# Graph attention with routed feed-forward: bucket-end fills on two queues, one-hots by scalars, chunk loads one chunk ahead, 110 batches in place of 112

### What is the reference?

```python
def gnn(x, edge_index, edge_attr, ...):          # x is layer-normalised first
    qkv = x @ Wqkv + bqkv                        # q, k: 16 heads of 8; v: 16 heads of 16
    s, t = edge_index                            # sources and destinations, 50000 each
    qe = q[s] * SCALE + (edge_attr @ Wq_rpe + bq_rpe)
    ke = k[t] + (edge_attr @ Wk_rpe + bk_rpe)
    compat = einsum('ehd,ehd->eh', qe, ke)
    attn = segment_softmax(compat, s)            # per source node and head
    return segment_sum(v[t] * attn, s)           # (3125, 256)

x = x + gnn(layernorm(x), (src, dst), edge_attr)
x = x + ffn(layernorm(x))                        # routed: only the top 1561 nodes are changed
```

### What was edited?

Four things are changed. (1) The 25 writes of empty pairs are split: 5 are issued by SyncE and 5 by ScalarE in the block of `order_edges`, and 15 by SyncE in the block of `place_edges`; GpSimd waits for all 25 as before. (2) The one-hots of the low seven bits in `place_edges`, one DVE instruction on 128x1024 bf16 elements, become 8 `tensor_scalar` instructions of 128x128, which read a float32 row and a float32 scalar per partition; a conversion `low_f` is added. (3) The load of the records of chunk n now waits for the scores of chunk n-3, whose place in the ring it takes, and no longer for those of chunk n-2; it stands ahead of the query loads of chunk n-1. (4) Batches are counted from the number of tiles that can hold an edge: 110, not 112. The last chunk has two batches.

```diff
+        def fill_ends(eng, engine, which):
+            pairs_v = records.rearrange("(t p r) w -> t p (r w)", p=16, r=PAIR // 16)
+            _, pairs = nc.values_load_multi_w_load_instructions(
+                last_pair_i[0:1, which.start:which.stop], engines=[engine], min_val=0, max_val=NT // 2 - 1,
...
+            for pair in pairs:
+                eng.dma_start(pairs_v[bass.ds(pair, 1)].rearrange("a p f -> p (a f)"), pairs_v[NT // 2 - 1]).then_inc(prefilled, 16)
@@ order_edges, SyncE
                 sp.wait_ge(prefilled, 16 * 4)
                 sp.wait_ge(pair_step, 2)
-                for first_bucket in range(0, NB, 5):
...
-                    for pair in pairs:
-                        sp.dma_start(pairs_v[bass.ds(pair, 1)].rearrange("a p f -> p (a f)"),
-                                     pairs_v[NT // 2 - 1]).then_inc(prefilled, 16)
+                fill_ends(sp, SP_ENGINE, range(0, 5))
@@ order_edges, ScalarE
+                act.wait_ge(prefilled, 16 * 4)
+                act.wait_ge(pair_step, 2)
+                fill_ends(act, ACT_ENGINE, range(5, 10))
@@ order_edges, VectorE
+                nc.vector.tensor_copy(low_f[:], low_i[:])
@@ place_edges, SyncE
+            for first_bucket in range(10, NB, 5):
+                fill_ends(sp, SP_ENGINE, range(first_bucket, first_bucket + 5))
             steps(sp, step)
@@ place_edges, VectorE
-                nc.vector.tensor_tensor(low_hot[:, u], iota_b[0:EP, None, 0:BN].broadcast_to([EP, HALF, BN]),
-                                        low_b[:, columns(n)].unsqueeze(2).broadcast_to([EP, HALF, BN]), ALU.is_equal)
+                for k in range(HALF):
+                    nc.vector.tensor_scalar(low_hot[:, u, k], c["iota"][0:EP, 0:BN], low_f[:, bass.ds(n * HALF + k, 1)], None, ALU.is_equal)
@@ attend
-        TOTAL = NSC * NBATCH
+        TOTAL = -(-((EP * EC + NB * (PAIR - 1)) // PAIR * 2) // BATCH)
@@ attend, SyncE
-            def chunk(n, r, u):
-
-                sp.wait_ge(score_ready, n * NBATCH + 1)
+            def records_of(n, u):
+
+                sp.wait_ge(score_ready, n * NBATCH - (NBATCH - 1))
                 sp.sem_inc(records_free, 1)
-                sp.wait_ge(src_wide_ready, n + 1)
+                sp.wait_ge(src_wide_ready, n)
                 sp.sem_inc(records_free, 1)
                 sp.dma_start(rec[:, u], records_v[bass.ds(n, 1)].rearrange("a p t w -> p (a t) w")).then_inc(records_in[u], 16)
-                query_blocks(n)
...
+            query_blocks(1)
+            with sp.Fori(0, (NSC - RING) // RING) as it:
+                for u in range(RING):
+                    records_of(it * RING + (u + RING), u)
+                    query_blocks(it * RING + (u + RING - 1))
+            for n in range(NSC // RING * RING, NSC):
+                records_of(n, n % RING)
+                query_blocks(n - 1)
+            query_blocks(NSC - 1)
@@ attend, GpSimd
                 for b in range(NBATCH):
+                    if not exists(n * NBATCH + b):
+                        break
@@ attend, TensorE
-                    pe.wait_ge(score_ready, m * NBATCH + (2 * NBATCH + 1))
+                    pe.wait_ge(score_ready, m * NBATCH + (2 * NBATCH + 1) if not isinstance(m, int) or m < NSC - 1 else TOTAL + (NBATCH + 1))
```

More of the change, by code:

```diff
@@ L14 @@
 SP_ENGINE = mybir.EngineType.SP
+ACT_ENGINE = mybir.EngineType.Activation
 NODES, DIM, EDGES, ATTRS = 3125, 256, 50000, 18
@@ L114, in order_edges @@
         high_b = sb("high_b", [EP, EC], BF16)
+        low_f = sb("low_f", [EP, EC])
         whole_b = sb("whole_b", [EP, EC], BF16)
@@ L142, in order_edges @@
         ps = [ctx.enter_context(nc.psum_tensor(f"ps_a{i}", [128, 512], F32)) for i in range(8)]
+        def fill_ends(eng, engine, which):
+            pairs_v = records.rearrange("(t p r) w -> t p (r w)", p=16, r=PAIR // 16)
+            _, pairs = nc.values_load_multi_w_load_instructions(
+                last_pair_i[0:1, which.start:which.stop], engines=[engine], min_val=0, max_val=NT // 2 - 1,
+                skip_runtime_bounds_check_because="ends of buckets, at least 1 pair and at most NT / 2, less 1, clamped at 0")
+            for pair in pairs:
+                eng.dma_start(pairs_v[bass.ds(pair, 1)].rearrange("a p f -> p (a f)"), pairs_v[NT // 2 - 1]).then_inc(prefilled, 16)
         with ExitStack() as first:
@@ L193, in _ @@
                 sp.wait_ge(pair_step, 2)
-                pairs_v = records.rearrange("(t p r) w -> t p (r w)", p=16, r=PAIR // 16)
-                for first_bucket in range(0, NB, 5):
-                    _, pairs = nc.values_load_multi_w_load_instructions(
-                        last_pair_i[0:1, first_bucket:first_bucket + 5], engines=[SP_ENGINE], min_val=0, max_val=NT // 2 - 1,
-                        skip_runtime_bounds_check_because="ends of buckets, at least 1 pair and at most NT / 2, less 1, clamped at 0")
-                    for pair in pairs:
-                        sp.dma_start(pairs_v[bass.ds(pair, 1)].rearrange("a p f -> p (a f)"),
-                                     pairs_v[NT // 2 - 1]).then_inc(prefilled, 16)
+                fill_ends(sp, SP_ENGINE, range(0, 5))
             @block.scalar
@@ L319, in _, with place_edges @@
                 last.then_inc(buckets_ready, 1)
-        place_edges(nc, c, ps, src_f, low_b, high_b, whole_b, iota_b, ident_b, dst_i, attr_sb, base, wqkv_sb, bqkv_sb, Wk, bk, Wq, bq, edges_in, nodes_in, prefilled, records, kv_rows)
-def place_edges(nc, c, ps, src_f, low_b, high_b, whole_b, iota_b, ident_b, dst_i, attr_sb, base, wqkv_sb, bqkv_sb, Wk, bk, Wq, bq, edges_in, nodes_in, prefilled, records, kv_rows):
+        place_edges(nc, c, ps, src_f, low_f, low_b, high_b, whole_b, iota_b, ident_b, dst_i, attr_sb, base, wqkv_sb, bqkv_sb, Wk, bk, Wq, bq, edges_in, nodes_in, prefilled, fill_ends, records, kv_rows)
+def place_edges(nc, c, ps, src_f, low_f, low_b, high_b, whole_b, iota_b, ident_b, dst_i, attr_sb, base, wqkv_sb, bqkv_sb, Wk, bk, Wq, bq, edges_in, nodes_in, prefilled, fill_ends, records, kv_rows):
     with ExitStack() as ctx:
@@ L815, in query_blocks @@
                     B = n * NBATCH + b
+                    if not exists(B):
+                        break
                     if not isinstance(n, int) or n > 0:
@@ L835, in _ @@
             sp.dma_start(rec[:, 2], records_v[2]).then_inc(records_in[2], 16)
-            for n in range(1, RING):
-                query_blocks(n)
-            all_chunks(sp, chunk, 1)
+            query_blocks(1)
[7 more added lines that the diff above has]
+            query_blocks(NSC - 1)
         @block.gpsimd
```

### What did one profiled run look like?

How to read it: one execution, slowest core, us unless ns; L and a number is a source line. 1 busy time by engine, 2 the same in 40 slices (tenths; PEclk the granted TensorE clock), 3 DMA queues, 4 the chain that set the end, 5 groups by cost and what they waited for, 6 DMA issues and landing times. The chain is left out here.

```text
span 1480.7 us, 30895 instructions
## 1 busy us (share of the span) xinstructions
PE 1219.5 (82%) x8159; PEld 972.1 (66%) x8159; DVE 1054.3 (71%) x2962; ACT 672.6 (45%) x1738; POOL 831.7 (56%) x858
## 2 busy tenths in 40 slices
PE   6277887778778777379999999999999987489997
PEld 5266665666666666157777777777777765367776
DVE  9365665666566656347888888888888867788993
ACT  0032222222222222257777777777777752233332
POOL 0057777777777777576767777677777740000000
PEclk9975555555555565569999999999999999699999
DMA  9301101110111011567767778777777792400002
GB/s 206 98 22 35 34 29 33 35 34 29 33 34 34 29 33 35 146 184 191 210 200 215 206 208 211 197 217 209 211 212 209 178 138 26 151 16 30 0 0 87
DMA packets 150313, 163.05 MB, mean 110 GB/s; under 512 B 77734, under 2 KB 126966, under 8 KB 150022
## 3 DMA queue, kind: packets, MB, share of 16 engines
q0 software_dynamic: 41216, 100.18, 25.9%
q1 hardware_dynamic: 105326, 58.39, 14.5%
q10 hardware_dynamic: 3736, 4.06, 1.1%
HBM read 118.59 MB, written 23.43 MB: 96 GB/s over the span
## 5 line engine op out<-in xcount | busy, mean ns | idle before, releaser
L851 POOL DMA_INDIRECT kv<-kv_rows,rec x448 | 434.2, 969 | 183.3 <-issue 142.5
L432 POOL DMA_INDIRECT edge_records<-record,slot x392 | 394.2, 1006 | 136.3 <-issue 128.3
L1125 PE MATMUL ps_z<-weighted,onehot 128*128 128x272 f32 x896 | 252.9, 407 | 25.2 <-DVE acc L1051 25.1
L1125 PEld LDWEIGHTS ps_z<-weighted,onehot 128*128 128x128 f32 x896 | 163.8, 193 | 55.4 <-DVE acc L1051 25.9
L624 PEld LDWEIGHTS ps_a<-running,low_rows 128*128 128x128 f32 x784 | 148.3, 286 | 33.9 <-issue 33.9
L624 PE MATMUL ps_a<-running,low_rows 128*128 128x25 f32 x784 | 146.1, 345 | 9.7 <-issue 9.6
L898 ACT ACTIVATE distance<-iota_row,rec 128x128 f32<-128x128 f32 x448 | 141.8, 390 | 4.6 <-DMA rec<-edge_records 4.6
L1058 DVE TENSOR_TENSOR weighted<-kv,ps_weights 128x1024 f32<-128x1024 f32 x112 | 135.7, 1212 | 6.9 <-ACT weights L904 6.9
L614 PE MATMUL ps_a<-ident_bf,low_b 128*128 128x128 bf16 x392 | 93.7, 287 | 48.8 <-DVE same_before L537 48.8
L1184 PE MATMUL ps_qk<-kv,ident 128*128 128x256 f32 x448 | 121.5, 395 | 10.6 <-DMA kv<-kv_rows,rec 10.6
L1051 DVE TENSOR_TENSOR acc<-acc,ps_z 128x272 f32 x224 | 96.1, 429 | 36.8 <-PE ps_z L1125 17.8
(11 more groups left out here) (221 smaller groups left out, 2265.4 us busy)
## 6 DMA issues: line engine op xcount, KB each, us to landing
q_pair<-q_sb SPq DMA_DIRECT2D x224, 96.0 KB
rec<-edge_records SPq DMA_DIRECT2D x28, 480.0 KB, 5.7
kv<-kv_rows,rec POOLq DMA_INDIRECT x448
edge_records<-record,slot POOLq DMA_INDIRECT x392, 2.2
kv_rows<-kv_out SPq DMA_DIRECT2D x25, 192.0 KB
x_sb<-in_x_dram ACTq DMA_DIRECT2D x1, 3072.0 KB
attr_sb<-in_edge_attr_dram SPq DMA_DIRECT2D x1, 2646.0 KB
x_again<-in_x_dram SPq DMA_DIRECT2D x4, 640.0 KB, 4.5
```

What stands on the lines that cost most here:

```text
L432: nc.gpsimd.indirect_dma_start(out=records, out_offset=bass.IndirectOffsetOnAxis(ap=slot[:, u, k:k + 1], axis=0), in_=record[:, u, k, :], ...
L851: nc.gpsimd.indirect_dma_start(out=kv[:, u, t, :], out_offset=None, in_=kv_rows, in_offset=bass.IndirectOffsetOnAxis(ap=rec[:, u, t, DST:D ...
L1125: last = nc.tensor.matmul(bank(pz, bz, k), onehot[:, pz, bz * BATCH + 2 * k + t], weighted[:, bz % 2, 2 * k + t].rearrange("p h d -> p (h ...
```

### How long did it take before?

| | |
|---|---|
| time, median of 3 runs | 1480.19 us (1479.39 to 1480.23) |
| profiled execution: its own time, and its span | 1482.75 us, 1480.7 us |
| busy over the span | PE 82%, DVE 71%, POOL 56%, ACT 45% |
| stage of counts and layout, until the block of `place_edges` | 0 to 72 us |
| `place_edges`, first to last scatter | 83.0 to 603.0 us, 392 scatters, mean 1006 ns each |
| gathers of `attend` | 611.3 to 1220.6 us, 448, median 946 ns |
| last work of `attend` | 1262 us |
| one write of an empty pair, from issue to landing | 2.1 us (median of 25) |
| one load of a chunk's records, to landing, from 1100 us on | 5.5 us least, 6.0 median, 18.4 greatest |
| two chunk loads in the steady part of `attend` | issued at 1139.29 and 1160.43 us |

### What was expected?

SyncE's fills bound the start, GpSimd the placing, PE, DVE and ACT mid-attention, late records the end. Gains of 13 + 14 + 18 = 45 us gave 1435 us, likely range 1422 to 1454 us.

### What happened to the run time?

The edit saved 1.5% of the run time.

The changed kernel took 1459.43 us (median of 4 runs, 1453.85 to 1460.43) beside 1480.10 us before (median of 4). The ratio is 0.9854, with an interval of 0.9837 to 0.9871: 21 us faster, and 5 us above the upper end of the range that was forecast. The profiled execution is the fastest of the four, 1453.85 us with a span of 1452.1 us, against a span of 1480.7 us before.

What follows compares the result with a forecast made beforehand.

Steps and rivals of the forecast that it cites:

- Mid-attention keeps its pace of 21.1 us a chunk: Attention loop: PE, DVE and ACT set 21.1 us a chunk, 5.3 us a batch; earlier chunk loads give nothing there.
- The start gains 13 us: Before the placing: fills split over two queues let the block begin near 54.5 us and scatters near 70, 13 us gained.
- The placing gains 14 us, by less stretching of scatters: Placing, bound by GpSimd: 392 scatters lose about 20 us to stretching; eight short one-hots let GpSimd in between, 14 us gained.
- The end gains 18 us: two batches less, and the late records of the last chunk come in time: Attention's end: batch 109 becomes the last, near 1213 us instead of 1231, with empty-record gathers about 7 us a batch.
- each short instruction contends and scatters wait for slots, 1490 us: Placing: SBUF contention and slot waits cost 1 us or more in each of 49 groups, about 1490 us; slower: 0.03.

### Why was the prediction wrong: three gains came, and the loop gave 25 us back?

**The cause of the missing gain.** The forecast was 45 us, from three terms; 21 us were measured (1459.43 against 1480.10 us). Replacing one VectorE instruction by eight, in five places of the program, moved the attention loop from behind 412 instructions to behind 462. From there each of the loop's 7 turns, at which it jumps back to its first instruction, leaves VectorE idle while its instructions are loaded (4.73 us at the turn near 780 us, where it waited 0.96 us before), TensorE waits for VectorE, and the turn comes 3.6 us late: 25.1 us over the loop. With 64 idle instructions (writes of one element that nothing reads) put ahead of the loop the changed kernel took 1436.31 us, 23 us less, in the middle of the forecast range. With 50 put into the kernel before, and no other edit, that one took 1507.08 us, 27 us more. The traces carry the mark of it between 640 and 1160 us: 40 transfers on the instruction queue in the two kernels with the stall, 5 to 7 in the four without. Since idle instructions of VectorE alone bring these transfers, they are VectorE's.

The Trainium skill, "Runtime: NRT & Kernel Launch", section "Instruction fetch mechanics", says that an engine's instructions come in blocks of 256, that most engines hold two, and that a taken branch whose target lies in neither must wait for a DMA. By that page a loop of 310 instructions would be held whole unless it begins in the last 53 or so of a block, when it reaches into a third; this is an estimate from its figures. The runs agree in kind: loops behind 412, 413 and 526 instructions give no stall, behind 462 there is one, in two different kernels. Where blocks begin relative to these counts no run here shows. The page gives a block as 16 KiB; the transfers in the trace are of 8 KB, five to a pass of the loop.

**"Mid-attention keeps its pace of 21.1 us a chunk."** This step failed, and it is the one that sank the forecast. That early chunk loads bring nothing there was right: with the stall moved away, 21 chunks took 445.5 us with early loads and 445.3 with late ones, against 445.6 before. But the pace was taken as untouched, because the diff changes no VectorE instruction of that loop. Only the added time of the eight one-hots was asked for, not their number in the program; nothing in the forecast's sum or in its ways to a slower time stands for the 25.1 us that the turns cost.

**"The start gains 13 us."** Right in mechanism and nearly in size: 11.6. Five fills on each of two queues let the next block begin at 54.3 us, forecast 54.5. The scatters waited for the other fills and began at 71.45 us, forecast 70.

**"The placing gains 14 us, by less stretching of scatters."** The size was nearly right, 12.4 us in the profile, the reason holds for a half to two thirds of it. With only the old one-hot instruction put back the time from the first to the last scatter was 515.1 us, with the eight 506.7 to 508.4: 6.7 to 8.4 us are the one-hots', and by median times the old instruction costs 7.5 us. Some 4 us more came from a side that the forecast didn't name, the first 40 scatters, whose slots are now ready ahead of them. That the size came so near is in part luck. Mean scatters fell from 1006 to 978 ns, not to the free 957: a scatter that began under the old instruction took 0.35 us longer than a free one, under the eight it still takes 0.09 us longer. The Trainium skill, "SBUF — State Buffer", section "SBUF: two separate sides", says that VectorE and GpSimd share one pair of ports, which GpSimd's instruction, or one of VectorE in a two-port mode or with two inputs in SBUF, holds from its start to its end. These scatters agree with it in kind, as the old instruction has two such inputs and stretched them by 0.35 us and the short ones by 0.09, though no run here separates the ports from other causes.

**"The end gains 18 us: two batches less, and the late records of the last chunk come in time."** Right in mechanism, too small in size: 22.9 us. The forecast let the last three batches run at 7 us each, since gathers of empty records seemed to land that slowly; they ran at 5.1 us, and none waited for its keys: the last gather is issued at 1183.1 us, 19.5 us ahead of the matmuls that read it, where before it was 11.4 us. The parts can be told from two kernels without the stalls, both with 64 idle instructions. From SyncE's load of records that waits for the scores of chunk 23 to the feed-forward's first load there were 122.9 us before, 111.7 with 110 batches and late loads (GpSimd still standing 11.16 us for the last records), and 102.1 with early loads. So the two batches are worth 11.2 us and the early loads 9.6 (5.7 by median times, 1441.98 against 1436.31 us). The last 2.1 of the 22.9 us go with a higher granted clock in that one execution of the changed kernel: the stretch from 10 to 20 us behind the last key matmuls had full clock there and 0.77 with the 64 idle instructions.

**Without the stall** the three terms are plain. The profiled execution of the changed kernel with 64 idle instructions gained 43.8 us over the one before: 12.3 to the first scatter, 10.6 in the placing, -0.4 in the first chunks, 0.2 in the loop, 20.8 at the end and 0.4 in the feed-forward (43.9 by rounding). Forecast were 13, 14, 0, 18 and 0. That the sum is within 2 us of 45 is luck in part, as one term is 3 us too large and another 3 us too small.

**The rival "each short instruction contends and scatters wait for slots, 1490 us"** did not happen. Between 100 and 560 us the waits of GpSimd for slots fell from 4.6 to 3.0 us; those for ScalarE's records rose from 0.3 to 5.8 us, so there is some such cost, 4 us over 44 groups at most and not 1 us in each.

### What carries over to other kernels?

Count instructions, not only their time: where an engine runs a long loop (here 310 instructions), an edit ahead of it, in another stage even, can make every turn stall, here 3.6 us each. In a profile the mark is idle time named issue, of several us, on the first instruction after a loop's turn, together with traffic on an instruction queue; some idle instructions ahead of the loop (64 here) test it in one run and may cure it. And load into a ring as soon as its place is free even where the middle of the pipeline doesn't wait for it: here the gain was at the end, where the last records came late and nothing hid it: 9.6 us in the profile, 5.7 by medians.

### What did the runs show of the hardware that was not expected?

Sixty-four useless instructions of VectorE made a kernel 1.6% faster (0.9696 against 0.9854 of the kernel before), and fifty made another 1.8% slower. A turn that has to load instructions left the engine idle 4.5 to 5.1 us in the one kernel and 4.7 to 6.0 in the other, seven turns each, with five transfers of 8 KB to a pass of the loop.

TensorE's granted clock rose from half to full speed 9 us after the attention's first key matmuls in two of the six profiled executions (the changed kernel, and the one before with 50 idle instructions) and 30 to 35 us after them in the four others. Stretches of 10 us (start:end, length, busy time and instructions of PE, PEld, DVE, ACT and POOL, granted clock, DMA share, GB/s), the changed kernel and then the one with 64 idle instructions, from 20 us after the last scatter on:

```profile
599.00:609.00 10.00, 7.59 (x56) 5.90 (x56) 2.75 (x4) 6.19 (x15) 7.56 (x9) 0.69 0.96 247
609.00:619.00 10.00, 6.21 (x59) 4.33 (x58) 5.41 (x12) 7.28 (x19) 7.56 (x9) 0.99 0.75 206
619.00:629.00 10.00, 7.76 (x39) 5.69 (x37) 2.73 (x5) 4.52 (x12) 7.56 (x9) 0.50 0.85 235
```

```profile
600.00:610.00 10.00, 7.14 (x44) 5.16 (x42) 2.18 (x4) 4.21 (x10) 7.56 (x9) 0.50 1.03 245
610.00:620.00 10.00, 8.17 (x40) 5.94 (x40) 1.95 (x3) 5.22 (x14) 7.56 (x9) 0.50 0.70 192
```

The second stands at 1.2 GHz in both stretches. The first reached 2.4 GHz at 605 us, fell back to 1.2 GHz from 619 to 629 us and then rose again. In the 10 us ahead of these stretches TensorE was busy 4.2 us in the first and 4.4 in the second, so nothing seen there tells them apart. From the last scatter to the load of records that waits for the scores of chunk 2 there are 85.3 and 85.7 us in the two executions with the early rise and 90.7 to 91.1 in the four others.

At the attention's end it is likewise. From the key matmuls of the last batch to the feed-forward's first load the changed kernel takes 32.4 us, the three other kernels of 110 batches 34.5 to 34.9. The stretch from 10 to 20 us behind these matmuls, the changed kernel and then the one with 64 idle instructions:

```profile
1212.00:1222.00 10.00, 8.32 (x42) 5.89 (x40) 8.61 (x20) 2.47 (x9) 0.00 (x0) 1.00 0.00 1
```

```profile
1194.00:1204.00 10.00, 9.12 (x37) 6.61 (x36) 7.29 (x12) 2.47 (x9) 0.00 (x0) 0.77 0.00 1
```

So 5.4 us in the first chunks and some 2 us at the end of the 28.6 us between the spans of the two profiled executions (1480.7 and 1452.1 us) come with the clock and not with the change. That may be why the profiled execution of the changed kernel (1453.85 us) is 4.7 to 6.6 us below its three others; their mean granted clock (0.824 to 0.831, beside 0.827) doesn't show it, and the clock's course is on record for profiled executions alone.
